# Edge-count table of tile 0: built in layer 0 in 16 parts, and multiplied with messages read back from memory

**Profiler page.** How to read it: one execution, slowest core, us unless ns; L and a number is a source line. 1 busy time by engine, 2 the same in 40 slices (tenths; PEclk the granted TensorE clock), 3 DMA queues, 4 the chain that set the end, 5 groups by cost and what they waited for, 6 DMA issues and landing times.

```text
span 2440.1 us, 42000 instructions
## 1 busy us (share of the span) xinstructions
PE 1926.1 (79%) x6690; PEld 1211.9 (50%) x6691; DVE 1348.7 (55%) x4890; ACT 239.8 (10%) x480; POOL 1380.0 (57%) x1511
## 2 busy tenths in 40 slices
PE   3475668957788889988889999788999968777765
PEld 2241224533355666644556676345567733444543
DVE  6674333553455666633546675245566633557676
ACT  2001112100000111110001111000111100000000
POOL 4300000267777776337777773777777737777773
PEclk8586678888899999986989999689999976778787
DMA  5000122333344444343445454344455543334342
GB/s 153 0 1 26 53 89 93 144 97 102 103 137 140 142 146 140 111 149 105 133 132 153 150 164 130 110 117 141 136 154 161 162 148 101 99 102 119 98 119 66
DMA packets 120157, 282.19 MB, mean 116 GB/s; under 512 B 28521, under 2 KB 52699, under 8 KB 119698
## 3 DMA queue, kind: packets, MB, share of 16 engines
q0 software_dynamic: 65664, 179.39, 26.4%
q10 hardware_dynamic: 43366, 89.46, 10.6%
q1 hardware_dynamic: 10972, 11.51, 1.6%
HBM read 214.32 MB, written 65.94 MB: 115 GB/s over the span
## 4 chain that ended last, share of the span: by engine, by line
PE 44%; issue 14%; POOL 14%; DVE 9%; DMA 9%; DVEq 5%; POOLq 2%; ACT 1%; ACTq 0%; SPq 0%
PE acc L668 21%; POOL space L448 14%; PE hp L596 8%; DMA space<-h_rows,idx_now 8%; PE pw L697 4%; PE pw L596 3%; PE acc L657 3%; DVEq L258 2%; PE rowb L677 1%; PE acc L617 1%; DVE S L1283 1%; POOLq L258 1%; DVEq L1298 1%; PE pw L570 1%; PE acc L660 1%
## 5 line engine op out<-in xcount | busy, mean ns | idle before, releaser
L448 POOL DMA_INDIRECT space<-h_rows,idx_now x1368 | 1316.3, 962 | 493.7 <-issue 403.3
L668 PE MATMUL acc<-space,S 128*128 x3432 | 1022.5, 437 | 173.6 <-SPq L334 128.4
L668 PEld LDWEIGHTS acc<-space,S 128*128 128x128 f32 x3432 | 658.5, 209 | 480.1 <-issue 403.1
L1386 DVE TENSOR_SCALAR S<-iota,ecol 128x128 f32<-128x128 f32 x1224 | 395.5, 366 | 491.0 <-PE acc L668 444.8
L424 POOL COPY idx_now<-idx 128x20 int32 x76 | 17.5, 230 | 467.3 <-DMA h_rows<-hst 467.1
L596 PE MATMUL hp<-held,XT 128*128 128x512 f32 (+1 forms) x544 | 274.7, 642 | 3.9 <-ACT XT L797 3.9
L1373 DVE SCALAR_TENSOR_TENSOR S<-iota,ecol,rowb 128x128 f32<-128x128 f32 x492 | 153.8, 347 | 188.8 <-PE acc L668 174.5
L596 PEld LDWEIGHTS hp<-held,XT 128*128 128x128 f32 x544 | 111.6, 210 | 119.6 <-issue 114.3
L697 PEld LDWEIGHTS pw<-hst,space 128*128 128x128 f32 x600 | 147.3, 326 | 16.0 <-issue 12.0
L697 PE MATMUL pw<-hst,space 128*128 128x256 f32 x600 | 152.3, 397 | 3.3 <-ACT hst L810 3.3
L657 PE MATMUL acc<-held,XT 128*128 128x256 f32 (+1 forms) x388 | 115.8, 426 | 48.5 <-issue 48.5
(11 more groups left out here) (337 smaller groups left out, 1307.7 us busy)
## 6 DMA issues: line engine op xcount, KB each, us to landing
h_rows<-hst ACTq DMA_DIRECT2D x100, 512.0 KB, 3.2
space<-h_rows,idx_now POOLq DMA_INDIRECT x1368, 2.8
space<-adj_rows ACTq DMA_DIRECT2D x75, 256.0 KB
adj_rows<-space ACTq DMA_DIRECT2D x4, 1600.0 KB, 7.4
x_rows<-X ACTq DMA_DIRECT2D x1, 3200.0 KB, 10.3
held<-x_rows ACTq DMA_DIRECT2D x1, 3200.0 KB, 12.7
X<-x SPq DMA_DIRECT2D x1, 3072.0 KB
held<-weights SPq DMA_DIRECT2D x16, 128.0 KB, 4.0
```

Of the source, the lines that this page charges most:

```text
L448: pool.indirect_dma_start(ring[:, k, :], None, h_gather, bass.IndirectOffsetOnAxis(ap=idx_now[:, k:k + 1], axis=0)).then_inc(landed[k], 16)
L668: nc.tensor.matmul(accs[t % 2][:, 0:D], S[:, at * J + j, :], ring[:, bass.ds((c + j) % SLOTS, 1), :].rearrange("p a d -> p (a d)"), start= ...
L1386: v.tensor_scalar(S[:, at * J + j, :], iota[:, t * P:(t + 1) * P], dst_c[:, bass.ds(c + j, 1)], inv_c[:, bass.ds(c + j, 1)], ALU.is_equal, ...
```

**Starting point.**

| | before |
|---|---|
| time, median of 3 (range) | 2445.63 us (2439.4 to 2446.39) |
| profiled execution, own time | 2441.85 us |
| its span in the profile | 2440.1 us |
| mean granted TensorE clock | 0.861 |
| TensorE busy | 1926.1 us (79%) |
| VectorE busy | 1348.7 us (55%) |
| GpSimd busy | 1380.0 us (57%) |
| ScalarE busy | 239.8 us (10%) |
| chain that ended last, by engine | PE 44%, issue 14%, POOL 14%, DVE 9%, DMA 9% |

**Reference program.**

```python
x = layernorm(x + x @ W0)                     # W0: 256x256, scattered from 50,000 weights
cnt = zeros(nodes, 4).at[dst, etype].add(1)
inv_deg = 1 / maximum(cnt[dst, etype], 1)
X = x
for l in range(4):
    h = einsum('ni,rio->rno', X, W[l])        # 4 relations
    msg = h[etype, src] * inv_deg[:, None]
    agg = segment_sum(msg, dst)
    out = agg + X @ root[l] + bias[l]
    out = (out - mean(out)) * rsqrt(var(out) + 1e-5) * gamma[l] + beta[l]
    X = elu(out) + X
x = layernorm(x + X)
```

**Modification.** The table is built during layer 0, in 16 windows of 8 nodes, one behind each of tiles 0 to 15; a visit's key matrix has 800 columns in place of 400, and TensorE multiplies it in two halves into the two banks of `pw`. The node products use two PSUM banks in turn in place of three. The table products of layers 1 to 3 are made in the layer that uses them: block t of the table and tile t of the messages are both loaded from memory, and the products of two blocks stand in each of tiles 1 to 13. Tile 0 of layers 1 to 3 is normalized behind tile 15, and its node products follow there. The buffers of the build move out of the ring's space. Cut to its core:

```diff
-WD = 4
+WD = 8
 NW = DN // WD
 TRC = NT * R
-WQ = 8
-VB = 4
+WQ = 2
+VB = 2
+WINDOWS = tuple(range(17))
+PAIRS = -(-NT // 2)
+ORDER = (*range(1, PAIRS + 2), 0, *range(PAIRS + 2, NT))
+PLACE = tuple(ORDER.index(t) for t in range(NT))
...
+            def edge_pairs(w):
                 first, end, off = window_visits(pe, w)
-                if w > 1:
-                    pe.wait_ge(s["win_out"], w - 1)
-                nc.tensor.matmul(wins[w % 2], zeros[:, 0:P], zeros[:, 0:1].to_broadcast([P, WD * TRC]), start=True, stop=True)
+                if w > 0:
+                    pe.wait_ge(s["win_out"], w)
+                for k in range(2):
+                    nc.tensor.matmul(pw[:, k, 0:half_win], zeros[:, 0:P], zeros[:, 0:1].to_broadcast([P, half_win]), start=True, stop=True)
                 with pe.Fori(first, end) as c:
                     n = c + off
                     pe.wait_ge(s["hot_edges"], n + 1)
                     pe.sem_inc(s["passed"], 1)
-                    nc.tensor.matmul(wins[w % 2], hot_src[:, bass.ds(n % VB, 1), :].rearrange("p b n -> p (b n)"),
-                                     hot_key[:, bass.ds(n % VB, 1), :].rearrange("p b n -> p (b n)"),
-                                     start=False, stop=True, skip_group_check=True).then_inc(s["visit_mm"], 1)
-                nc.tensor.matmul(wins[w % 2][:, 0:1], zeros[:, 0:P], zeros[:, 0:1], start=False, stop=True, skip_group_check=True).then_inc(s["win_mm"], 1)
+                    for k in range(2):
+                        m = nc.tensor.matmul(pw[:, k, 0:half_win], hot_src[:, bass.ds(n % VB, 1), :].rearrange("p b n -> p (b n)"),
+                                             hot_key[:, bass.ds(n % VB, 1), k * half_win:(k + 1) * half_win].rearrange("p b n -> p (b n)"),
+                                             start=False, stop=True, skip_group_check=True)
...
+            def dense_product(l, t):
+                pe.wait_ge(s[f"ld_h{t % 2}"], loads_of(l, t) * 16)
+                pe.wait_ge(s["adj_ready"], l * NT + (t + 1 - NT))
                 pe.sem_inc(s["passed"], 1)
                 of = adj[:, t % 2, :].rearrange("p (d r) -> p d r", r=R)
-                for i in range(DT):
-                    for r in range(R):
-                        m = nc.tensor.matmul(dense[:, i * D:(i + 1) * D], of[:, i * P:(i + 1) * P, r], hst[:, t % 2, r * D:(r + 1) * D],
-                                             start=False, stop=True, skip_group_check=True)
+                for r in range(R):
+                    m = nc.tensor.matmul(dense, of[:, :, r], h_back[t % 2][:, r * D:(r + 1) * D], start=False, stop=True, skip_group_check=True)
                 m.then_inc(s["dense_mm"], 1)
...
@@ -732,30 +730,25 @@
                     four(t, last_t, t % 2, w_t + last_t, gb_t + last_t)
                     if t > 1:
                         messages(t - 2, True)
-                    if t == 3:
-                        dense_start(1)
-                    if t > 2:
-                        dense_product(t - 3 + NT, t - 3, t - 3)
+                    for w in windows_after(t):
+                        edge_pairs(w)
                 messages(NT - 2, False)
-                dense_product(NT - 3 + NT, NT - 3, NT - 3)
                 messages(NT - 1, False)
-                for t in (NT - 2, NT - 1):
-                    dense_product(t + NT, t, t)
-            def aggregate(l, t, lm, lg, between):
...
-                if between:
-                    if t > 1:
-                        dense_product(l * NT + (t - 2 + NT), l * NT + (t - 2), t - 2)
-                    if t > DT:
-                        turn(l * NT + (t + NT - 1), t - 1)
+                if t <= PAIRS:
+                    for u in range(2 * t - 2, min(2 * t, NT)):
+                        dense_product(l, u)
+                if behind and t > DT:
+                    turn(l * NT + (PLACE[t - 1] + NT), t - 1)
                 with pe.Fori(lo_t + 2 * J, last_t + J, J) as c:
                     four(t, c, 0, lm + w_t + c, lg + gb_t + c)
...
-                    turn(l * NT + (t + NT), t)
-                    node_products(l * NT + (t + NT), t, l + 1)
-                dense_start(l + 1)
+                dense_start(l)
                 for t in range(DT, NT):
                     aggregate(l, t, lm, lg, True)
                     if t > DT:
-                        node_products(l * NT + (t + NT - 1), t - 1, l + 1)
-                dense_product(l * NT + (2 * NT - 2), l * NT + (NT - 2), NT - 2)
+                        node_products(l * NT + (PLACE[t - 1] + NT), t - 1, l + 1)
+                    if t == PAIRS + 2:
+                        turn(l * NT + (PLACE[0] + NT), 0)
+                        node_products(l * NT + (PLACE[0] + NT), 0, l + 1)
                 turn(l * NT + (2 * NT - 1), NT - 1)
                 node_products(l * NT + (2 * NT - 1), NT - 1, l + 1)
-                dense_product(l * NT + (2 * NT - 1), l * NT + (NT - 1), NT - 1)
             lm = entry(pe, T_LM + L - 1, 0, MAXV)
             lg = entry(pe, T_LG + L - 1, 0, MAXV)
+            dense_start(L - 1)
             for t in range(DT, NT):
...
-                q = w // WQ
-                if q > 1:
-                    act.wait_ge(s["adj_saved"], (q - 1) * 16)
+                at, q = w % WQ * WD, w // WQ
+                if at == 0 and q > 0:
+                    act.wait_ge(s["adj_saved"], q * 16)
                 act.wait_ge(s["win_mm"], w + 1)
-                at = w % WQ * WD
-                nc.scalar.activation(stage[:, q % 2, :, at:at + WD, :].rearrange("p t d r -> p d t r"),
-                                     wins[w % 2].rearrange("p (d t r) -> p d t r", d=WD, r=R), ACT.Copy).then_inc(s["win_out"], 1)
+                for k in range(2):
+                    d = at + k * WD // 2
+                    m = nc.scalar.activation(stage[:, :, d:d + WD // 2, :].rearrange("p t d r -> p d t r"),
+                                             pw[:, k, 0:half_win].rearrange("p (d t r) -> p d t r", d=WD // 2, r=R), ACT.Copy)
+                m.then_inc(s["win_out"], 1)
                 if w % WQ == WQ - 1:
                     act.wait_ge(s["win_out"], w + 1)
                     act.dma_start(adj_rows.rearrange("t p (q n) -> q p t n", q=NW // WQ)[q],
-                                  stage[:, q % 2, :, :, :].rearrange("p t d r -> p t (d r)")).then_inc(s["adj_saved"], 16)
+                                  stage.rearrange("p t d r -> p t (d r)")).then_inc(s["adj_saved"], 16)
             def x_transposed(u):
...
+            def blocks_in(l, k):
+                for t in range(2 * k, min(2 * k + 2, NT)):
+                    if l > 1 or t > 1:
+                        act.wait_ge(s["dense_mm"], (l - 1) * NT + (t - 1 if t > 1 else 0))
+                    act.dma_start(adj[:, t % 2, :], adj_rows[t]).then_inc(s[f"ld_adj{t % 2}"], 16)
+                    act.dma_start(h_back[t % 2], h_rows[l % 2][t * P:(t + 1) * P, :]).then_inc(s[f"ld_h{t % 2}"], 16)
+            def layer_in(l):
+                act.wait_ge(s["h_stored0"], (l + 1) * (16 * (NT // 2 + 1)))
+                act.wait_ge(s["h_stored1"], (l + 1) * (16 * (NT // 2)))
+                blocks_in(l, 0)
+            def rows_out(l, p, t):
+                products_out(l * NT + (p + NT), p, t, (l + 1) % 2, (l + 1) * (NT // 2 + 1 - p % 2) + p // 2)
+            def windows_out(t):
+                for w in windows_after(t):
+                    window_out(w)
+            windows_out(0)
             for t in range(NT):
                 if t > 0:
                     transposed(t - 1 + NT, t - 1)
                 elu_exp(t)
                 if t > 0:
-                    rows_out(0, t - 1)
+                    rows_out(0, t - 1, t - 1)
+                windows_out(t + 1)
             transposed(2 * NT - 1, NT - 1)
-            rows_out(0, NT - 1)
+            rows_out(0, NT - 1, NT - 1)
+            act.wait_ge(s["adj_saved"], 16 * (NW // WQ))
+            act.wait_ge(s["inv_hot"], 16)
+            act.dma_start(inv_b, inv_hot.to_broadcast([P, DT * R * P])).then_inc(s["inv_all"], 16)
...
+            def edge_columns():
+                dve.wait_ge(s["inv_hot"], 16)
+                v.tensor_copy(iota_h, iota[:, 0:WD * TRC])
...
-            scale_first(NT - 3)
-            layer_norm_elu(0, NT - 1, tile_end(NT - 1), features(NT - 1))
-            scale_first(NT - 2)
-            scale_first(NT - 1)
+                    layer_norm_elu(0, t - 1, t - 1, end_before, features(t - 1))
+                else:
+                    edge_columns()
+                for w in windows_after(t):
+                    edge_pairs(w)
+            layer_norm_elu(0, NT - 1, NT - 1, tile_end(NT - 1), features(NT - 1))
             dve.wait_ge(s["inv_add"], total + (J + 1))
             dve.sem_inc(s["passed"], 1)
...
-                    if t > 1:
-                        scale_of(t - 2)
+                    if t <= PAIRS:
+                        for u in range(2 * t - 2, min(2 * t, NT)):
```

(183 more changed lines are left out.)

51 lines of the change are left out of this document (13 added, 38 removed).

**Predicted.** Gathers on GpSimd were taken to limit layer 0's tiles 0 to 5, and TensorE the late half of layers 1 and 2. Sum: -84 + 29 - 16 + 3 = -68, so 2378 us, range 2335 to 2428.

**Effect.** Run time went down by 1.2%.

| | before | after |
|---|---|---|
| time, median | 2443.74 us | 2413.9 us (2411.19 to 2416.16) |
| ratio to before, 95% interval | | 0.9879 (0.9859 to 0.9899) |
| span of the profiled execution | 2440.1 us | 2409.5 us |
| mean granted TensorE clock | 0.861 | 0.874 |

The kernel is 30 us faster, less than half of the forecast 68 us. The lines of the page after that answer to the ones shown of before: the span, the engines' busy times, then groups with their count, busy time, mean ns and idle time before.

A forecast was written before the change was run, and what follows sets the result against it.

The forecast's parts named there:

- The preparation, forecast -84 us: Before layer 0: moving the table build out saves 12 x (14 - 7) = 84 us, 7 us allowed for a late-rising clock.
- Layer 0, forecast +29 us: In layer 0: 9 us for early visits, 58 for tiles 6 to 15, less 38 for table products leaving: +29 us.
- the ring absorbs the early visits: Layer 0, tiles 0 to 5: GpSimd's gathers limit, 36 slots absorb most visits, 3 us left for each of tiles 3 to 5.
- table products leaving layer 0, forecast -38 us for 19 tiles: Layer 0, tiles 6 to 24: four products of a table block, 4 x 0.40 us, leave, 2 us with waits.
- A visit at 1.2 us: Table build in layer 0: VectorE 0.43 us for 800 columns, 0.25 us, and 0.5 us register work, 1.2 us a visit.
- Layers 1 and 2, forecast -8 us each: Layers 1 and 2: 18 us saved in TensorE-bound late half, 5 given back by tile 0's products, 5 lost early.
- Layer 3, forecast +3 us: Layer 3: gains the table blocks while gathers bind, costing +3 us.
- Slower by all visits exposed, 2457 us: Layer 0, strongest way to slower: visits hide nowhere, 146 us all on the path, 2457 us; chance of slower 0.08.

**Why the prediction was right in direction and wrong in size.**

The main cause of the measured outcome: the visits of the table build (one matrix pair each for 128 edges) cost nearly as much in layer 0 as in front of it. Left out of the kernel before, 112 visits give back 105.7 us of the profiled execution (2440.1 to 2334.4); left out of the changed kernel, 96 visits give back 94.5 us (2409.5 to 2315.0). Moving them therefore gains only 11.2 us. The other 19.4 us (2334.4 to 2315.0) come from everything else: the preparation became 43.9 us shorter even without visits, mainly since the window frames (clearing, copies, stores) left it, and layer 0 and the layers behind it became longer by 24.5 us (591.9 + 1367.8 against 572.4 + 1362.8).

- **The preparation, forecast -84 us, measured -150.6.** Direction right, size too small, for two reasons. The forecast took 225 us as the start of the stretch with windows and put 12 tiles into it at 14 us each, but the node products start at 181 us; 44 us of it were not counted, and the 12 tiles took 17.7 us each. And it allowed 7 us a tile for a clock that rises late, where 25 tiles took 132 us, 5.3 us each: 12 x (17.7 - 5.3) = 149 us. Without windows the granted clock was 0.99 (near the level of 2.4 GHz) in the whole stretch, where it was 0.68 with them. The Trainium skill, TensorE: Matmul & The Clock Gate, Part 1: The HAM clock gate, says that the clock granted follows how busy the array has been. The traces agree, with TensorE 95% busy at 0.99 and 63% busy at 0.68, and 83% busy at 0.91 with empty windows.
- **Layer 0, forecast +29 us, measured +111.7. This is where the prediction failed, in two steps.** It charged 67 us for the visits with their frames and took off 38 us for the table products. The visits alone cost 89.3 us of layer 0, and all the rest made it 22.4 us longer instead of 38 us shorter.
- **First failed step: the ring absorbs the early visits.** The forecast said that GpSimd's gathers limit tiles 0 to 5 and that the ring of 36 slots absorbs most of the visits there, 9 us left. The 55 visits there cost 52.7 us. In the ten tiles after it 41 visits cost 38.1 us, where 58 were charged with the frames. Before the first window of a kernel with its windows behind tiles 8 to 23 the gathers do limit (GpSimd busy 0.72 of the stretch, 0.96 with its issue gaps), but the ring made up little of a pause. Tiles 1 to 5 took 134.6 us without visits and 168.1 us with 35 of them, which by the median of 1.18 us a visit stopped the aggregation for some 41 us. So the engines behind the ring won back about 8 of 41 us (an estimate from these times). With the windows GpSimd waited 135.0 us for free slots between 500 and 900 us (28.4 before), so it no longer limited these tiles. That the early place hides a part is true all the same: with the windows behind tiles 8 to 23 the kernel took 2437.1 us, 23 us more.
- **Second failed step: table products leaving layer 0, forecast -38 us for 19 tiles.** Between tiles 15 and 23, where neither kernel has windows, layer 0 took 115.9 us before and 111.8 after: 0.5 us a tile, not 2. TensorE lost 11.4 us of work there (107.9 us busy before, 96.6 after), and 6.9 us of it came back as waits for VectorE's matrices (7.8 to 14.7 us). The rest of the difference shows without visits too: layer 0 is 19.5 us longer than in the kernel before without visits. The 2.9 us left of the 22.4 are the difference between the kernel before with and without its visits (569.5 and 572.4 us). VectorE there stands 51 us more in gaps that no semaphore explains (56.7 us against 5.5 in layer 0), at the windows and behind the stores of the table. That these gaps are the cause wasn't tested, and why they come stays open.
- **A visit at 1.2 us.** It recurs every 1.18 us in the median, about 1.03 us where it runs quickest; there 800 columns took 0.43 us as forecast, and the register work and handover 0.35 us where 0.5 was put. This is right, and not where the sum failed.
- **Layers 1 and 2, forecast -8 us each, measured -3.4 and -4.7** (from the last tile's normalization to the next layer's). The mechanism was right: in layer 1, tiles 15 to 24 went from 109.3 to 93.1 us. Tile 0's normalization and products took back 6.5 us, the early tiles 3.8, and the rest is at the layer's beginning.
- **Layer 3, forecast +3 us, measured +14.7.** Tiles 1 to 14 took 8.4 us more with the blocks in them, and tile 0's normalization behind tile 15 another 5.4. It isn't the reading back of the messages: with all but a row of each block left unread the kernel took 2411.3 us, the same. That the eight products a tile do it, at a time when TensorE also has the aggregation, is argued and was not tried by itself.
- **Slower by all visits exposed, 2457 us.** Nearly all visits were exposed, and the time was still 2413.9, since the preparation gave 67 us more than this rival assumed. Two errors of the forecast stood against each other: without the 67 us that the preparation gave beyond the forecast, the 83 us that layer 0 missed by would have made the forecast's sum 15 us slower than before. That the measured time lies inside the stated range of 2335 to 2428 us is luck to that extent.

**What to carry to other kernels.**

Work moved from one stage to another gains only what the new stage hides. To know that, ask whether the engines behind the queue can catch up after a pause, not whether the queue's producer is busy now; here they won back about 8 of 41 us. Read the start of a stage from the first start of its instructions, not from the first long piece in the chain of waits. Of 1.6 us of matmuls taken from a tile in which VectorE was nearly as slow as TensorE, only 0.5 us came back here. A window isn't only its visits: its frame brought gaps on VectorE that no sum of instructions had shown.

**What the runs showed of the hardware.**

A store of 800 KB from SBUF took 5.2 to 7.1 us from issue to its last packet in pieces of 256 bytes, and 3.5 to 4.3 us in rows of 6400 bytes, both without visits; the kernel took 2315.4 and 2316.3 us. In these kernels VectorE then made gaps of 3.5 to 4.8 us, with no semaphore to explain them, behind six of the eight stores with small pieces and behind five with whole rows; they are not explained. The Trainium skill, Runtime: NRT & Kernel Launch, Instruction fetch mechanics, says that a taken branch out of the loaded pages makes a fetch of code by DMA before execution goes on; no run here shows whether that is what waits behind the store, and in ten of the eleven gaps no packet of the two instruction queues in the traces starts.
